# A pipelined four-layer graph block: attention scores as one fp16 matmul per head over stacked high and low rows

### Which function is being tuned?

```python
h = jnp.maximum(_layernorm(x, axis=-1), 0.0)      # x is 128 x 128 x 256, fp32
x = x + _L0_gnn_ref(h, adj, Wq, Wk, Wv)           # masked q.k, rows normalised, times v
h = jnp.maximum(_layernorm(x, axis=-1), 0.0)
x = x + _L1_gnn_ref(h, adj, ...)                  # attention with 8 heads of 32, below
h = jnp.maximum(_layernorm(x, axis=-1), 0.0)
x = x + _L2_gnn_ref(h, W, a, beta, adj)           # graph attention, below
h = jnp.maximum(_layernorm(x, axis=-1), 0.0)
x = x + _L3_gnn_ref(h, adj, adj, b)

# in _L1_gnn_ref: q = x @ Wq + bq, k = x @ Wk + bk, v = x @ Wv + bv, cut into 8 heads
scores = jnp.einsum('bqhd,bkhd->bhqk', q, k) / jnp.sqrt(jnp.float32(HD))   # HD = 32
scores = scores + (1.0 - adj)[None, None, :, :] * -1000000000.0
attn = jax.nn.softmax(scores, axis=-1)

# in _L2_gnn_ref: h = x @ W, s1 = h @ a1, s2 = h @ a2
e = jax.nn.leaky_relu(s1[:, :, None] + s2[:, None, :], negative_slope=ALPHA)
e = e * mask[None, :, :]
att = jax.nn.softmax(e, axis=2)
```

### Which lines change?

The queries and keys leave PSUM as fp16 high parts (ScalarE) and low parts (VectorE). 48 SBUF-to-SBUF transfers per group, issued by SyncE, stack them: 96 rows for each head, which are (q high, q high, q low) against (k high, k low, k high). The scores of a unit are four fp16 matmuls of 128x128 with 96 rows. `widen_keys` is gone. s1 and s2 are scaled by GpSimd, and s2 is spread by four fp32 transposes of a column read with stride 0. The negation of the layer-2 maxima moves from VectorE to GpSimd. The orders of all engines are new.

```diff
         @block.sync
+            def stack(g, m, parts, pieces, stacks, stacked, drained):
+                sp.wait_ge(R1[m].drained.sem, R1[m].drained.at(g, drained))
+                for h in range(HQ):
+                    for r, part in enumerate(pieces):
+                        sp.dma_start(stacks[g.parity][r * HD:(r + 1) * HD, m * HQ + h, :],
+                                     parts[part][h * HD:(h + 1) * HD, m, :]).then_inc(stacked[m], 16)
...
             def iteration(i):
+                stack_queries(g2, 1)
+                stack_keys(g2, 1)
+                load(i.ahead(1), 0)
+                stack_keys(g1, 0)
+                stack_queries(g1, 0)
+                store(g5, 0)
...
         @block.tensor
             def scores(g, u):
-                pe.wait_ge(k_wide_ready.sem, k_wide_ready.at(g, m + 1))
-                pe.wait_ge(R1[m].drained.sem, R1[m].drained.at(g, 3))
-                last = mm(S.tensor[:], qT[g.parity][:, m, b * N:(b + 1) * N],
-                          k_wide[g.parity][:, m, b, :, :].rearrange("p h n -> p (h n)"), start=True, stop=True)
+                if b == 0:
+                    pe.wait_ge(k_stacked[m], g.times(16 * len(K_PARTS) * HQ, 16 * len(K_PARTS) * HQ))
+                    pe.wait_ge(q_stacked[m], g.times(16 * len(Q_PARTS) * HQ, 16 * len(Q_PARTS) * HQ))
+                for h in range(HQ):
+                    last = mm(S.tensor[:, h * N:(h + 1) * N], q_stack[g.parity][:, m * HQ + h, b * N:(b + 1) * N],
+                              k_stack[g.parity][:, m * HQ + h, b * N:(b + 1) * N], start=True, stop=True)
...
-                    pe.wait_ge(s2_ready.sem, s2_ready.at(g, 3))
-                    for part in range(2):
-                        last = mm(R2.tensor[:], ones_half[:], s2_eye[part][:].rearrange("p b n -> p (b n)"),
-                                  start=(part == 0), stop=(part == 1))
+                    pe.wait_ge(s_ready.sem, s_ready.at(g, 1))
+                    for b in range(GB):
+                        last = transpose(R2.tensor[:, b * N:(b + 1) * N], s_true[:, b, 1:2].to_broadcast([P, N]), ident[:])
...
         @block.scalar
+            def keys(g, m):
+                high_out(R1[m], g, 1, k[0][:, m, :], k_high_ready, ACT.Identity, bias=bk_scaled[:, m:m + 1])
             def queries(g, m):
-                copy_out(R1[m], g, 2, qT[g.parity][:, m, :], func=ACT.Identity, bias=bq_scaled[:, m:m + 1],
-                         scale=q_unscale[:, 0:1])
+                high_out(R1[m], g, 2, q[0][:, m, :], q_high_ready, ACT.Identity, bias=bq_scaled[:, m:m + 1])
...
         @block.vector
             def keys(g, m):
-                v.tensor_scalar(kT[:, m, :], R1[m].tensor[:], k_unscale[:, 0:1], bk_cols[:, m:m + 1], ALU.mult, ALU.add)\
+                v.scalar_tensor_tensor(k[1][:, m, :], R1[m].tensor[:], bk_scaled[:, m:m + 1], k[0][:, m, :],
+                                       ALU.add, ALU.subtract).then_inc(R1[m].drained.sem, 1)
+            def queries(g, m):
+                v.scalar_tensor_tensor(q[1][:, m, :], R1[m].tensor[:], bq_scaled[:, m:m + 1], q[0][:, m, :],
+                                       ALU.add, ALU.subtract).then_inc(R1[m].drained.sem, 1)
...
-                    v.tensor_scalar(negmax2[:], max2[:], minus_e_scale[:, 0:1], None, ALU.mult).then_inc(max2_ready.sem, 1)
-            def spread_s2(g, _):
-                v.tensor_scalar(s2_cols[0][:], hp[:, :, D + 1], s2_scale[:, 0:1], None, ALU.mult)\
-                v.scalar_tensor_tensor(s2_cols[1][:], hp[:, :, D + 1], s2_scale[:, 0:1], s2_cols[0][:],
-                for part in range(2):
-                    last = v.tensor_tensor(s2_eye[part][:], ident_half[:].unsqueeze(1).to_broadcast([P, GB, N]),
-                                           s2_cols[part][:].unsqueeze(2).to_broadcast([P, GB, N]), ALU.mult)
...
         @block.gpsimd
+            def true_s(g, _):
+                p.tensor_scalar(s_true[:], hp[:, :, D:D + 2], e_scale[:, 0:1], 0.0, ALU.mult, ALU.add)\
+            def negate_max2(g, _):
+                p.tensor_scalar(negmax2[:], max2[:], -1.0, 0.0, ALU.mult, ALU.add).then_inc(negmax2_ready.sem, 1)
-            def widen_keys(g, m):
-                    last = p.tensor_scalar(k_wide[g.parity][:, m, :, h, :], kT[:, m, :].rearrange("p (b n) -> p b n", b=GB),
-                                           head_rows[:, h:h + 1], 0.0, ALU.mult, ALU.add)
```

More of the change, by code:

```diff
@@ L59 @@
 H_SCALE, W_NORM = 64.0, 2048.0
-T_SCALE = V_SCALE = H_SCALE
-S2_SCALE = 16.0
+T_SCALE = H_SCALE
+H1_SCALE, QK_NORM = 8.0, 256.0
+V_SCALE = H1_SCALE
+NORM_SCALES = (H_SCALE ** -2, H1_SCALE ** -2, H_SCALE ** -2, 1.0)
 SCALED = ("A0", "w0v", "w1q", "w1k", "w1v", "w1o", "w2", "wa")
 SQUARES_MIN, SQUARES_MAX = 1e-36, 1e36
+QK_SQUARES_MIN = 1e-20
 PASSES = ((0, 0), (0, 1), (1, 0))
+Q_PARTS = (0, 0, 1)
+K_PARTS = (0, 1, 0)
+STACK = len(Q_PARTS) * HD
 LAST = 5
@@ L159, in build @@
         bq_cols, bk_cols, bv_cols = (sb(n, [P, C]) for n in ("bq_cols", "bk_cols", "bv_cols"))
-        bq_scaled = sb("bq_scaled", [P, C])
+        bq_scaled, bk_scaled = (sb(n, [P, C]) for n in ("bq_scaled", "bk_scaled"))
+        b_junk = sb("b_junk", [P, C])
         bias1 = sb("bias1", [P, D])
         w2_aug = pair("w2_aug", [P, C, D + 2])
[L163 to L168, removed]
+        w_squares, b_squares, w_total, w_rnorm, w_power, w_scale, w_unscale, w_span, w_part = (
+            sb(n, [P, len(SCALED)]) for n in ("w_squares", "b_squares", "w_total", "w_rnorm", "w_power", "w_scale", "w_unscale",
                                               "w_span", "w_part"))
-        q_unscale, v0_unscale, k_unscale, out_unscale, hp_unscale, e_scale, minus_e_scale, s2_scale, s2_unscale = (
-            sb(n, [P, 1]) for n in ("q_unscale", "v0_unscale", "k_unscale", "out_unscale", "hp_unscale",
-                                    "e_scale", "minus_e_scale", "s2_scale", "s2_unscale"))
+        s_scale, minus_s_unscale, v0_unscale, out_unscale, hp_unscale, e_scale = (
+            sb(n, [P, 1]) for n in ("s_scale", "minus_s_unscale", "v0_unscale", "out_unscale", "hp_unscale",
+                                    "e_scale"))
         beta_col = sb("beta_col", [P, 1])
@@ L200, in build @@
         v0 = sb("v0", [P, GB, D])
-        qT = [sb(f"qT{p}", [P, C, COLS]) for p in range(2)]
-        kT = sb("kT", [P, C, COLS])
-        k_wide = [sb(f"k_wide{p}", [P, C, GB, HQ, N]) for p in range(2)]
+        q, k = pair("q", [P, C, COLS]), pair("k", [P, C, COLS])
+        q_stack, k_stack = ([sb(f"{n}_stack{p}", [STACK, C * HQ, COLS], F16) for p in range(2)] for n in "qk")
         v1 = [sb(f"v1_{p}", [P, GB, D]) for p in range(2)]
@@ L226, in build, with staged @@
         gain3m = sb("gain3m", [P, GB])
-        def staged(parity, at, shape):
-            flat = k_wide[parity][:].rearrange("p c b h n -> p (c b h n)")[:, at:at + int(np.prod(shape))]
+        def staged(tile, at, shape):
+            flat = tile[:].rearrange("p b d -> p (b d)")[:, at:at + int(np.prod(shape))]
             return flat.rearrange("p (c d) -> p c d", c=shape[0]) if len(shape) == 2 else flat
[L233 to L238, removed]
+        w0q_in, w0k_in, w0v_in, w1q_in, w1k_in, w1v_in, w1o_in = (
+            staged(tile, half * C * D, [C, D]) for tile, half in
+            ((x2[0], 0), (x2[0], 1), (x2[1], 0), (x2[1], 1), (x3[0], 0), (x3[0], 1), (x3[1], 0)))
+        bo_rows = staged(x3[1], C * D, [D])
+        w2_in = staged(e_z, 0, [C, D + 2])
+        a_rows, wa_junk = staged(xhat2, 0, [2 * D]), staged(xhat2, 2 * D, [D])
+        bv_wide = staged(xhat2, 3 * D, [C, P])
+        one_minus_adj = sb("one_minus_adj", [P, P])
         S = bank("S", UNITS)
@@ L273, in build @@
         x1_bias_ready = counter("x1_bias_ready", 1)
-        k_wide_ready = counter("k_wide_ready", C)
+        q_high_ready, k_high_ready = (counter(n, C) for n in ("q_high_ready", "k_high_ready"))
+        q_stacked, k_stacked = ([sem(f"{n}_stacked{m}") for m in range(C)] for n in "qk")
         exps_ready = counter("exps_ready", UNITS)
@@ L278, in build @@
         leaky_ready = counter("leaky_ready", 1)
-        max2_ready = counter("max2_ready", 2)
-        s2_ready = counter("s2_ready", 3)
+        max2_ready = counter("max2_ready", 1)
+        negmax2_ready = counter("negmax2_ready", 1)
+        s_ready = counter("s_ready", 1)
         exp2_ready = counter("exp2_ready", 1)
@@ L353, in _, with load @@
         def _(sp):
-            def load(g):
+            @for_group
+            def load(g, _):
                 if counts(R0.drained.at(g.ahead(-2), 10)):
@@ L358, in load, with store, stack_keys, stack_queries @@
                 sp.dma_start(x0[g.parity][:], x_groups[g.index()]).then_inc(x0_loaded[g.parity], 16)
-            def store(g):
+            @for_group
+            def store(g, _):
                 sp.wait_ge(x4_ready.sem, x4_ready.at(g, GB))
                 sp.dma_start(out_groups[g.index()], x3[g.parity][:]).then_inc(stored[g.parity], 16)
-            load(Group(0, 0))
```

(179 more changed lines are left out.)

72 lines of the change are left out of this document (26 added, 46 removed).

### What did one profiled run look like?

One profiled execution on the slowest core, in us unless ns is written; L12 is line 12 of the kernel. 1 busy time (PEld: TensorE's weight loads), 2 busy tenths in 40 slices (PEclk: granted clock), 3 DMA queues, 4 the chain that ended last, 5 costly groups with the idle time before them and its releaser, 6 DMA issues.

```text
span 1605.6 us, 37728 instructions
## 1 busy us (share of the span) xinstructions
PE 1459.8 (91%) x10451; PEld 947.2 (59%) x10451; DVE 1322.7 (82%) x5036; ACT 1039.6 (65%) x3417; POOL 1064.5 (66%) x1548
## 2 busy tenths in 40 slices
PE   3799999999999999999999999999999999998753
PEld 2456666565665666566566656666566656665431
DVE  3367989898988889888998989898898988988742
ACT  3166677677676767767676767677676777777632
POOL 1377777677776767777676768767676776776510
PEclk6699999999999999999999999999999999999865
DMA  3000000000000000000000000000000000000000
GB/s 90 13 14 28 2 28 27 28 27 27 26 27 1 26 27 27 27 26 27 0 27 27 27 27 27 27 27 2 26 27 27 27 27 26 13 15 14 1 27 13
DMA packets 37671, 37.27 MB, mean 23 GB/s; under 512 B 2352, under 2 KB 37424, under 8 KB 37552
## 3 DMA queue, kind: packets, MB, share of 16 engines
q1 hardware_dynamic: 37552, 36.12, 6.8%
HBM read 19.34 MB, written 16.78 MB: 22 GB/s over the span
## 4 chain that ended last, share of the span: by engine, by line
PE 69%; DVE 12%; issue 6%; ACT 6%; DVEq 1%; POOL 0%; ACTq 0%; POOLq 0%
PE R L434 27%; PE S L510 11%; PE O L434 5%; PE PT L519 5%; PE R L427 4%; PE PV L532 4%; PE R L577 4%; PE R L570 4%; DVE e_masked L1015 4%; PE R L476 3%; DVE e_leaky L1007 2%; PE R L471 2%; ACT e_sum L730 2%; ACT probs L708 2%; DVE t_low L899 1%
## 5 line engine op out<-in xcount | busy, mean ns | idle before, releaser
L708 ACT ACTIVATE probs<-scores,negmax 128x128 f32<-128x128 f32 x1024 | 395.4, 391 | 3.2 <-DVE negmax L963 3.2
L963 DVE CUSTOM_DVE_ANT_0 scores<-S,mask 128x128 f32<-128x128 f32 x1024 | 235.5, 285 | 79.6 <-PE S L510 74.0
L1288 POOL TENSOR_TENSOR probs<-probs,rsums 128x512 f32<-128x512 f32 x256 | 265.0, 1040 | 38.1 <-DVE rsums L973 37.6
L510 PE MATMUL S<-k_wide,qT 128*128 128x512 f32 x512 | 270.1, 609 | 3.7 <-DVE negmax L963 3.7
L1281 POOL TENSOR_SCALAR k_wide<-kT,head_rows 128x512 f32<-128x512 f32 x256 | 205.3, 818 | 68.0 <-DVE kT L946 67.5
L1217 POOL TENSOR_SCALAR xhat<-x,negmean,rstd 128x256 f32<-128x256 f32 x384 | 218.1, 579 | 21.2 <-POOL rstd L1208 21.2
L708 ACT ACTIVATION_READ_ACCUMULATOR probs<-scores,negmax 128x1 f32 x1024 | 195.6, 191 | 0.0
L872 DVE BATCH_NORM_STATS2 stats<-x 128x6 f32<-128x256 f32 x512 | 185.8, 415 | 8.7 <-DMA x<-in_x 4.2
L663 ACT ACTIVATE hT_high<-R 128x512 f16<-128x512 f32 x192 | 114.1, 594 | 104.3 <-PE R L427 103.1
L1264 POOL TENSOR_TENSOR relsq<-relT 128x512 f32<-128x512 f32 x32 | 33.3, 1040 | 213.3 <-DVE relT L906 213.3
L519 PEld LDWEIGHTS PT<-ident,probs 128*128 128x128 f32 x1024 | 123.8, 141 | 54.4 <-issue 34.2
(11 more groups left out here) (174 smaller groups left out, 4083.5 us busy)
## 6 DMA issues: line engine op xcount, KB each, us to landing
x<-in_x SPq DMA_DIRECT2D x32, 512.0 KB, 3.4
out<-x SPq DMA_DIRECT2D x32, 512.0 KB, 3.3
k_wide<-in_L_gnn_Wq SPq DMA_DIRECT2D x2, 256.0 KB, 4.3
k_wide<-in_L_gnn_Wk SPq DMA_DIRECT2D x2, 256.0 KB, 4.6
k_wide<-in_L_gnn_Wv SPq DMA_DIRECT2D x2, 256.0 KB, 4.9
k_wide<-in_L_gnn_Wo SPq DMA_DIRECT2D x1, 256.0 KB, 5.3
k_wide<-in_L_gnn_W SPq DMA_DIRECT2D x1, 256.0 KB, 3.9
k_wide<-in_L_gnn_a SPq DMA_DIRECT2D x1, 256.0 KB, 4.2
```

The lines of the kernel that those rows point to most:

```text
L510: last = mm(S.tensor[:], qT[g.parity][:, m, b * N:(b + 1) * N], k_wide[g.parity][:, m, b, :, :].rearrange("p h n -> p (h n)"), start=True, ...
L708: last = activation(probs[:, u % 4, h, :], scores1[:, u % 2, h, :], ACT.Exp, scale=-1.0, bias=negmax[:, u, h:h + 1], accum_out=sums[:, u, ...
L963: last = v.tensor_tensor_reduce(scores1[:, u % 2, h, :], S.tensor[:, h * N:(h + 1) * N], mask1[:], -1.0, BIG, ALU.add, ALU.min, negmax[:, ...
L1288: p.tensor_tensor(probs[:, u % 4, :, :], probs[:, u % 4, :, :], rsums[:, u, :].unsqueeze(2).to_broadcast([P, HQ, N]), ALU.mult)\
```

### How long did it take before?

| | before |
|---|---|
| median of 3 runs | 1610.67 us (1610.09 to 1613.4) |
| span of the profiled execution | 1605.6 us |
| TensorE (PE) busy | 1459.8 us, 91% |
| VectorE (DVE) busy | 1322.7 us, 82% |
| ScalarE (ACT) busy | 1039.6 us, 65% |
| GpSimd (POOL) busy | 1064.5 us, 66% |
| busy in the 45 us from 700 to 745 us | PE 44.67, DVE 40.34, ACT 32.88, POOL 34.30 us |
| granted TensorE clock in that stretch | 1.00 |
| chain that ended last | PE 69%, DVE 12%, issue 6%, ACT 6% |
| scores matmuls, busy in all | 270.1 us |
| `widen_keys` on GpSimd, busy in all | 205.3 us |

### What was predicted before the run?

The prediction had TensorE setting the pace before, with VectorE's about 38 us per iteration the floor after. With 2 to 3 us of waiting it gave 40.3 us instead of 44.1, 125 us over some 33 iterations: 1485 us, range 1430 to 1560.

### Faster or slower?

The edit cost 15.9% of the run time.

The changed kernel takes 1864.42 us (median of 4 runs, 1862.2 to 1865.31) where the kernel before takes 1610.38 us (median of 4 runs, 1600.9 to 1613.4). The ratio, estimated from all the runs, is 1.1592, with a 95% interval of 1.1556 to 1.1629: 16% slower, where 1485 us was forecast.

A forecast was written before the change was run, and what follows sets the result against it.

The forecast's parts named there:

- I allow 2 to 3 us of waiting: TensorE's waiting for the stacks before the fifth unit, allowed at 2 to 3 us per iteration.
- 24 issues and a landing against some 11 us of other work: Before the fifth unit: 24 issues (11.3 us) and a landing of 2 to 3 us, with some 11 us of other work between.
- an issue was priced at 0.47 us: Transfers: one issue takes 0.47 us, so 48 take 22.6 us and fit.
- The prediction's way to a slower kernel: Landing 7 us later: each iteration waits 9 us for the stacks, time about 1650 us; slower overall had chance 0.07.
- 40.3: The forecast iteration in us, 3.8 us less than 44.1; over some 33 iterations 125 us, giving 1485 us.
- that takes 5.1 us off TensorE's path: Scores matmuls on TensorE fall from 6.9 to 1.8 us per iteration, taking 5.1 us off its path.
- 3.8 us off the iteration: The whole iteration falls from 44.1 to about 40.3 us, 125 us over some 33 iterations.
- VectorE had room before the change: TensorE sets the pace, VectorE close behind: busy 40.34 us in 45 us, or 39.5 us per 44.1 us iteration.
- 6 us of waiting of TensorE in the chain behind 717 us: TensorE's wait behind VectorE's layer-2 softmax and the low part after it, about 6 us, keeps its place in the order.
- some 1.2 us lighter, about 38 us per iteration: VectorE loses copies, diagonals and tiny operations, gains four low parts (2.8 us), and at about 38 us becomes the floor.
- the estimate of 690 ns: VectorE's four new low parts, priced like the diagonals of some 690 ns, 2.8 us in all.

### Why was the prediction wrong?

**The main cause of the slower kernel (1864.4 us instead of 1610.4) is the line of issues on SyncE's queue.** An issue of one of the small transfers takes 0.59 us and is followed by a gap of 0.04 us. Between VectorE's low part of the second half's queries and the fifth unit's scores stand 24 of them: first the 12 of these queries, then the 12 of the keys, whose low part had been ready 20 us before that of the queries. They run from 892.53 to 907.77 us, the last one lands at 909.05 us, and TensorE, idle since 903.45 us, starts at 909.10. The low part of the next queries comes behind that unit in the orders, and the wait comes back in each iteration (eight waits of up to 6.5 us in 400 us). Shown by swapping two lines on SyncE, so that only the 12 queries stand behind the low part: 1613.8 us instead of 1864.4, ratio to the kernel before 1.0035 (1.0005 to 1.0064). Bytes play no part: with a quarter of them and all 48 issues the kernel took 1865.7 us, and with all of them in 4 issues 1584.4 us.

**The step that failed first: "I allow 2 to 3 us of waiting".** The right place was named, and the right mechanism: 24 issues and a landing against some 11 us of other work. But an issue was priced at 0.47 us, from the loads at the start (0.50 us there from one start to the next, 5.40 to 6.39 us for two), and measured 0.63 us with its gap: 24 make 15.2 us, not 11.3. The landing (1.9 us, against 2 to 3) and the other work between (10.9 us, from 892.53 to 903.45, against some 11) were near. That leaves 15.2 + 1.3 - 10.9 = 5.6 us of idle TensorE, where the 1.3 us are the landing beyond the last issue's own time (907.77 to 909.05). The whole iteration lost 7.0 us to the order of the issues (53.0 us against 46.0 with the two lines swapped). The prediction's way to a slower kernel, a landing 7 us later, had the right wait and the wrong part of it: the issues came late, the landing didn't. Its sum was off as well: 7 us more than 40.3 are 3.2 us above 44.1, or about 1716 us, not 1650. On the fixed cost the Trainium skill (DMA: Bandwidth & Descriptors, section "Anatomy of one DMA — SWDGE (gpsimd) path") states about 2.0 us per transfer, for transfers issued by GpSimd; the 1.8 to 1.9 us to landing here, issued by SyncE, are near that. The Trainium skill (DMA: Bandwidth & Descriptors, section "Issuing engines are not separate DMA queues") says that the time to initiate a DMA "is usually small relative to the DMA itself". Here it is not: 0.59 us is a third of 1.9 us, and 24 in a line outweigh the landing eight times.

**The step that failed second: "that takes 5.1 us off TensorE's path", and 3.8 us off the iteration.** The first half came true for the scores (a unit takes 0.23 us on the chain instead of 0.86), the second did not. With the issues out of the way (4 instead of 48) an iteration took 46.0 us, and 46.3 us before the change. The cheap scores alone in the kernel before, without transfers and new orders, gave 1.3 us per iteration and 1564.5 us (ratio 0.972). Of the 10.6 us per iteration between the forecast (3.8 us less) and the result (6.8 us more), about 6 us are this gain that didn't come and about 4.7 us the wait for the stacks (7.0 us, where 2.3 were added). Nor do the prediction's own terms give its 40.3 us: 44.1 less 5.1 plus 2 to 3 us are 41 to 42 us, about 1510 to 1540 us; 40.3 is the 38 us of VectorE plus 2.3.

VectorE had room before the change, as predicted: 61 ns more in each of its 1024 maxima, 2.0 us per iteration, cost nothing (ratio 0.9978). But room in VectorE isn't the same as a gain from TensorE. The two hand results back and forth. The prediction read 6 us of waiting of TensorE in the chain behind 717 us; in that whole stretch of 45 us TensorE idled 0.33 us. What the chain shows there is that for 6 us the work that ended last was on ScalarE and VectorE (the sums and the masked softmax of layer 2, then the low part of t). Less work on TensorE beside it should gain nothing; that is argued from the chain, and the cheap scores alone agree with it. And the stretch was one of the short iterations of 44.1 us. In each long one VectorE first idles 2.0 us at the start of its loop, and TensorE then waits up to 2.9 us for that low part. With the cheap scores alone the short iterations fell by 1.6 us, to 42.5, and TensorE's waits for the low part of t were 19.0 us in 400 us, 13.2 us before.

**The term that was mis-sized: VectorE "some 1.2 us lighter, about 38 us per iteration".** Its busy time fell from 1322.7 to 1310.3 us, 0.4 us for each of 32 groups, and it stood at 41.3 us per group before, not at 39.5. The low parts of the keys and queries cost 732 and 746 ns, near the estimate of 690 ns. Missed was one word of the diff: the maxima now take their factor from a column in SBUF instead of a constant, and go from 285 to 346 ns, 2.0 us for the 32 in a group. Against that the masked maxima of layer 2, which the change leaves alone, fell from 517 to 293 ns, 0.9 us for the 4 in a group; why wasn't tried. With the constant back, in the kernel with one transfer per stack, the time fell from 1584.4 to 1547.6 us and the iteration by 1.6 us: after the change VectorE's work does count.

In the kernel with one transfer per stack VectorE is idle for some 5.5 us per iteration (46.0 us less 1295.2 / 32 = 40.5 us of work). The largest share stands at one place, the leaky step of layer 2, which the new order puts first in VectorE's loop. In every second iteration VectorE idles 4.1 us ahead of it, though its input from ScalarE is ready (at 755.21 us the step starts, at 751.34 us that input is done), and TensorE waits 3.5 us for the low part of t behind it. With 48 small transfers the same idle time is 2.0 us. What VectorE waited for (us in total, times, longest), 600 to 1000 us, with one transfer per stack and with the two lines swapped:

```profile
DVE e_leaky L1057 <- issue: 16.1, 4, 4.1
```

```profile
DVE e_leaky L1059 <- issue: 7.7, 4, 2.0
```

The trace names nothing that ends this wait, and no run here changes the loop, so its cause is open. How much of the rest the new orders cause wasn't tried either.

### What carries over to other kernels?

When a product's operands are laid out by many small transfers, count the issues on the queue between the last input and the first use, at what such an issue takes in the trace (0.63 us here, whatever its size), and sort them by when their source is ready: sending what was ready long ago behind what came last cost 250 us here. Work taken off the busiest engine is worth only what the engines that feed it allow; the cheap form put alone into the old kernel, however inexact, measures that (1.3 of 5.1 us here) before anything is rebuilt. The chain in one stretch isn't the program: look at a long iteration as well as a short one (44.1 and 47.4 to 50.6 us here). And a constant that becomes a column is a new operand: multiply its price by the number of times the instruction runs.

### What did the runs show of the hardware that was not expected?

- An issue on SyncE's queue takes 0.59 us for transfers from SBUF to SBUF of 8, 32 and 384 KB alike, and 0.38 to 0.50 us for the loads from memory.
- VectorE idles at the start of its loop, every second iteration, with nothing shown that it waits for: 2.0 us in the kernel before, in the changed one with the two lines swapped and with the cheap scores alone (2.0 to 2.1 us), and 4.1 to 4.3 us in the two kernels with one 384 KB transfer per stack.
- A small maxima operation of VectorE (128x128, fp32, its input in PSUM) takes 284 or 285 ns with a constant factor and 344 to 347 ns with one from a column, in the old kernel and in the new.
- TensorE's granted clock dropped behind its idle stretches. In stretches of 5 us in the changed kernel (window, its length, TensorE's busy us, granted clock, DMA share, GB/s):

```profile
900.00:905.00 5.00, 3.45 (x26) 1.00 0.20 54
905.00:910.00 5.00, 0.90 (x7) 0.86 0.24 68
910.00:915.00 5.00, 5.00 (x45) 0.80 0.22 77
915.00:920.00 5.00, 5.00 (x39) 1.00 0.05 13
```

  After the gap of 5.65 us the granted clock is 0.50 from 909.10 to 912.00 us, the lower of the engine's two levels (1.2 instead of 2.4 GHz), and 1.00 from 912.00 us on. The 24 small matmuls of layer 0 took 2.10 us there, and 1.34 us in the kernel before, so some of the time lost behind a gap is the clock's, 0.76 us in these 24. The clock's mean over the program was 0.891 in the changed kernel. It follows the waits: it rose when the two lines were swapped (0.915 to 0.936), with all work of TensorE as it was.
